# Triangular factors made beside the first bisection pass, the recurrent layer in one block, and the batch-normalised layer merged with what precedes it

### Which function is being tuned?

```python
def _L0_gnn_ref(features, A, W1, b1, W2, b2):
    ...
    _, U = jnp.linalg.eigh(L_norm)
    agg = jnp.einsum('mn,bnd->bmd', U.T, features)
    h = jax.nn.relu(agg @ W1 + b1)
    out = h @ W2 + b2
    return jnp.einsum('nm,bmd->bnd', U, out)
def _L1_gnn_ref(x, adj, Wg0, bg0, Wg1, bg1, Wih, Whh, bih, bhh):
    h = jax.nn.relu(jnp.einsum('ts,bsh->bth', adj, x @ Wg0 + bg0))
    h = jax.nn.relu(jnp.einsum('ts,bsh->bth', adj, h @ Wg1 + bg1))
    for p in range(1, MAX_SKIP + 1):     # MAX_SKIP = 4
        nw = Tv // p
        wins = h[:, :nw * p, :].reshape(Bv * nw, p, Hd)
        last = _lstm_last(Wih[p - 1], Whh[p - 1], bih[p - 1], bhh[p - 1], wins)
        idx = jnp.arange(nw) * p + (p - 1)
        h = h.at[:, idx, :].set(last.reshape(Bv, nw, Hd))
    return h
def _L2_gnn_ref(features, A, W1, b1, g1, be1, W2, b2, g2, be2):
    ...
    agg = jnp.einsum('nm,bmd->bnd', A_hat, features)
    h = jax.nn.relu(_batchnorm(agg.reshape(-1, d) @ W1.T + b1, g1, be1))
    return _batchnorm(h @ W2.T + b2, g2, be2).reshape(b, n, -1)
for layer in (L0, L1, L2, L3):           # L3 is causal attention
    x = x + layer(jnp.maximum(_layernorm(x, axis=-1), 0.0))
```

### What does the change do?

The factors T are made during sweep 0, one of 22 steps in each of its blocks 2 to 23: a step is four to ten matmuls into the PSUM bank that was free and one ACT copy out of it. The product T is left where tau was. DVE's first operation of a block of the sweeps (all five) waits for `rescale` only, and no longer for the last row of the block before. `back_transform` only applies the groups: it turns V between its matmuls, subtracts tile by tile as each product comes, and shares the copies with ACT. The recurrent layer is one block without loops, in which a chunk waits for its own predecessors. `batchnorm_layers` turns and adds the recurrent result, takes the layer norm in groups of four batches and aggregates in one block; its loops are unrolled, and H is read in place without POOL's staging copy.

```diff
+FACTOR_STEPS=22
+FACTOR_START=2
...
+                pool.wait_ge(factor_sb,2)
+                nc.gpsimd.affine_select(out=M[0][:],in_=M[0][:],compare_op=ALU.is_gt,fill=0.0,base=0,pattern=[[0,NT],[1,P]],channel_multiplier=-1).then_inc(masked,1)
...
+                def factor(i):
+
+                    if i>0: pe.wait_ge(factor_sb,i)
+                    q,part=divmod(i-1,3)
+                    if i==0:
+                        for b in range(NT):
+                            ins=nc.tensor.matmul(F[:,b:b+1],tau[0:1,b*P:(b+1)*P],ident[0:1,0:1],start=True,stop=True)
+                    elif i==1:
+                        for b in range(NT):
+                            for t in range(b,NT):
+                                ins=nc.tensor.matmul(Fb(b),V[:,t,b*P:(b+1)*P],V[:,t,b*P:(b+1)*P],start=t==b,stop=t==NT-1)
+                    elif i==2:
+                        pe.wait_ge(masked,1)
+                        for b in range(NT):
+                            ins=nc.tensor.transpose(Fb(b),M[0][:,b,:],ident[:])
+                    elif i==3:
+                        for b in range(NT):
+                            nc.tensor.matmul(Fb(b),ident[:],MT[0][:,b,:],start=True,stop=False)
+                            ins=nc.tensor.matmul(Fb(b),ident[:],ident[:],start=False,stop=True)
+                    else:
+                        o=(q-1)%2
+                        for b in range(NT):
+                            if part==0: ins=nc.tensor.matmul(Fb(b),MT[o][:,b,:],M[o][:,b,:],start=True,stop=True)
+                            if part==1: ins=nc.tensor.matmul(Fb(b),M[o][:,b,:],MT[o][:,b,:],start=True,stop=True)
+                            if part==2:
+                                nc.tensor.matmul(Fb(b),ident[:],TT[o][:,b,:],start=True,stop=False)
+                                ins=nc.tensor.matmul(Fb(b),M[1-o][:,b,:],TT[o][:,b,:],start=False,stop=True)
+                    ins.then_inc(factor_ps,1)
...
+                        if s==0 and 0<=h-FACTOR_START<FACTOR_STEPS: factor(h-FACTOR_START)
...
+                def factor(i):
+
+                    act.wait_ge(factor_ps,i+1)
...
+                    if i==1 or i==FACTOR_STEPS-1:
+                        if i==1: act.wait_ge(factor_sb,1)
+                        else: act.wait_ge(tcol_sb,1)
+                        for b in range(NT):
+                            out=M[0][:,b,:] if i==1 else tau[:,b*P:(b+1)*P]
+                            ins=nc.scalar.activation(out,Fb(b),ACT.Copy,scale=tcol[:,1 if i==1 else 0,b:b+1])
+                        ins.then_inc(factor_sb,1)
+                        return
+                    if i==2: out=MT[0]
+                    elif i==3: out=TT[0]
+                    else: out=(M,MT,TT)[part][q%2]
+                    nc.scalar.copy(out[:].rearrange("p b c -> p (b c)"),F[:]).then_inc(factor_sb,1)
...
+                        if s==0 and 0<=h-FACTOR_START<FACTOR_STEPS: factor(h-FACTOR_START)
                     squares(BLOCKS-1)
+                    if s==0: act.wait_ge(factor_sb,FACTOR_STEPS)
...
-                            v.wait_ge(swp,max(p_at,sc_at))
+                            v.wait_ge(swp,sc_at)
                             r.inc(nc.vector.scalar_tensor_tensor(out=older[:],in0=poly[:,(h-1)%2,BLK-1],scalar=SIGN_BIAS,in1=sc[:],op0=ALU.add,op1=ALU.mult))
...
-                for b in range(NT):
-                    for t in range(NT):
-                        ins=nc.tensor.transpose(psum[b][:,t*P:(t+1)*P],V[:,t,b*P:(b+1)*P],ident[:])
-                    n.inc(ins)
-                    for t in range(b,NT):
-                        ins=nc.tensor.matmul(psum[4][:,b*P:(b+1)*P],V[:,t,b*P:(b+1)*P],V[:,t,b*P:(b+1)*P],start=t==b,stop=t==NT-1)
-                    n.inc(ins)
-                    n.inc(nc.tensor.matmul(psum[5][:,b:b+1],tau[0:1,b*P:(b+1)*P],ident[0:1,0:1],start=True,stop=True))
...
-                for q in range(1,7):
-                    o=(q-1)%2
-                    pe.wait_ge(dv,base+3*(q-1))
-                    for b in range(NT):
-                        nc.tensor.matmul(psum[0][:,b*P:(b+1)*P],MT[o][:,b,:],M[o][:,b,:],start=True,stop=True)
-                    for b in range(NT):
-                        ins=nc.tensor.matmul(psum[1][:,b*P:(b+1)*P],M[o][:,b,:],MT[o][:,b,:],start=True,stop=True)
-                    n.inc(ins)
-                    pe.wait_ge(dv,base+3*(q-1)+2)
-                    for b in range(NT):
-                        ins=nc.tensor.matmul(psum[2][:,b*P:(b+1)*P],M[1-o][:,b,:],TT[o][:,b,:],start=True,stop=True)
-                    n.inc(ins)
-                base+=18
                 for x,b in enumerate(reversed(range(NT))):
-                    pe.wait_ge(dv,base+NT+3*x)
+                    if x: pe.wait_ge(u_sb,done_with(x))
                     for t in range(b,NT):
                         ins=nc.tensor.matmul(psum[3][:],V[:,t,b*P:(b+1)*P],U[:,t,:],start=t==b,stop=t==NT-1)
-                    n.inc(ins)
-                    pe.wait_ge(dv,base+NT+3*x+1)
-                    n.inc(nc.tensor.matmul(psum[7][:],TT[0][:,b,:],W[:],start=True,stop=True))
-                    pe.wait_ge(dv,base+NT+3*x+2)
+                    ins.then_inc(w_ps,1)
+                    if x>=2: pe.wait_ge(vt_sb,x-1)
                     for t in range(b,NT):
-                        ins=nc.tensor.matmul(psum[t if t<3 else 4][:],VT[:,b,t*P:(t+1)*P],W2[:],start=True,stop=True)
-                    n.inc(ins)
-                pe.wait_ge(dv,base+4*NT)
+                        ins=nc.tensor.transpose(TURN[x%2][:,t*P:(t+1)*P],V[:,t,b*P:(b+1)*P],ident[:])
+                    ins.then_inc(vt_ps,1)
+                    pe.wait_ge(w_sb,x+1)
+                    nc.tensor.matmul(psum[7][:],TT[:,b*P:(b+1)*P],W[:],start=True,stop=True).then_inc(w2_ps,1)
+                    pe.wait_ge(w2_sb,x+1); pe.wait_ge(vt_sb,x+1)
+                    for t in range(b,NT):
+                        nc.tensor.matmul(CHANGE[t][:],VT[:,b,t*P:(t+1)*P],W2[:],start=True,stop=True).then_inc(up_ps,1)
+                pe.wait_ge(u_sb,done_with(NT)); pe.wait_ge(vt_sb,NT)
...
+            @block.scalar
+            def _(act):
+                for x,b in enumerate(reversed(range(NT))):
+                    act.wait_ge(vt_ps,x+1)
+                    nc.scalar.copy(VT[:,b,b*P:N],TURN[x%2][:,b*P:N]).then_inc(vt_sb,1)
+                for t in (1,3):
+                    act.wait_ge(ut_ps,t+1)
+                    nc.scalar.copy(UT[:,t,:],(psum[5],psum[6],psum[3],psum[7])[t][:]).then_inc(ut_sb,1)
+                act.wait_ge(ut_sb,2)
...
                 for x,b in enumerate(reversed(range(NT))):
-                    v.wait_ge(ps,p0+3*x+1)
-                    link(nc.vector.tensor_copy(W[:],psum[3][:]))
-                    v.wait_ge(ps,p0+3*x+2)
-                    link(nc.vector.tensor_copy(W2[:],psum[7][:]))
-                    v.wait_ge(ps,p0+3*x+3)
-                    for t in range(b,NT):
-                        ins=nc.vector.tensor_tensor(U[:,t,:],U[:,t,:],psum[t if t<3 else 4][:],ALU.subtract)
-                        if t<NT-1: ll.inc(ins); v.wait_ge(loc,ll.at())
-                    link(ins)
-                for t in range(NT):
-                    v.wait_ge(ps,p0+3*NT+t+1)
-                    link(nc.vector.tensor_copy(UT[:,t,:],psum[5 if t==3 else t][:]))
+                    v.wait_ge(w_ps,x+1)
+                    if x: v.wait_ge(w2_ps,x)
+                    nc.vector.tensor_copy(W[:],psum[3][:]).then_inc(w_sb,1)
+                    v.wait_ge(w2_ps,x+1)
+                    if x: v.wait_ge(up_ps,done_with(x))
+                    nc.vector.tensor_copy(W2[:],psum[7][:]).then_inc(w2_sb,1)
+                    for k,t in enumerate(range(b,NT)):
+                        v.wait_ge(up_ps,done_with(x)+k+1)
+                        nc.vector.tensor_tensor(U[:,t,:],U[:,t,:],CHANGE[t][:],ALU.subtract).then_inc(u_sb,1)
+                for t in (0,2):
+                    v.wait_ge(ut_ps,t+1)
+                    nc.vector.tensor_copy(UT[:,t,:],(psum[5],psum[6],psum[3],psum[7])[t][:]).then_inc(loc,1)
+                v.wait_ge(loc,2)
...
-def lstm_pass(nc, sem, psum, p, HT, WihT, WhhT, gate_bias):
...
+def recurrent_layer(nc, sem, psum, HT, WihT, WhhT, gate_bias):
...
+    steps=[(p,j,s,u) for p in range(1,MAX_SKIP+1) for j in range(B//batches(p)//2) for s in range(p) for u in range(2)]
...
+                for n,(p,j,s,u) in enumerate(steps):
+                    if u: continue
+                    for v_ in range(2):
+                        q=n+v_
+                        if q>=2: pe.wait_ge(gates_sb,q-1)
+                        if s==0 and outs_needed(p,2*j+v_): pe.wait_ge(outd,outs_needed(p,2*j+v_))
+                        for g in GATES:
+                            if s==0 and g==F_: continue
+                            ins=nc.tensor.matmul(shaped(p,bank(p,v_,g)),WihT[:,(p-1)*4+g,:],nodes(p,2*j+v_,s),start=True,stop=s==0)
+                            if s==0: ins.then_inc(gates_ps,2 if g==G else 1)
```

(138 more changed lines are left out.)

222 lines of the change are left out of this document (72 added, 150 removed).

### What does the profiler show before the change?

One profiled execution on the slowest core, in us unless ns is written; L12 is line 12 of the kernel. 1 busy time (PEld: TensorE's weight loads), 2 busy tenths in 40 slices (PEclk: granted clock), 3 DMA queues, 4 the chain that ended last, 5 costly groups with the idle time before them and its releaser, 6 DMA issues. The chain is left out here.

```text
span 5156.1 us, 58802 instructions
## 1 busy us (share of the span) xinstructions
PE 3458.6 (67%) x10754; PEld 2181.0 (42%) x10777; DVE 3826.3 (74%) x24187; ACT 1601.7 (31%) x5460; POOL 31.9 (1%) x50
## 2 busy tenths in 40 slices
PE   4777777777777678866666664420479977885667
PEld 3555555666655577742222222210334423322334
DVE  7988889998999999988999999999543122214444
ACT  2444443333333333323222220000023253324454
POOL 0000000000000000000000000000000000000000
PEclk6555555555555555567887786655589989997889
DMA  0000000000000000000000000000200000000000
GB/s 9 1 1 1 1 1 1 1 1 1 1 1 1 1 1 1 1 1 1 1 1 1 1 1 1 1 0 0 56 0 1 1 0 0 0 0 0 0 14 19
DMA packets 14132, 15.86 MB, mean 3 GB/s; under 512 B 571, under 2 KB 10214, under 8 KB 13798
## 3 DMA queue, kind: packets, MB, share of 16 engines
q1 hardware_dynamic: 13798, 12.48, 0.9%
HBM read 8.28 MB, written 4.19 MB: 2 GB/s over the span
## 5 line engine op out<-in xcount | busy, mean ns | idle before, releaser
L231 PE MATMUL ps<-dot_parts,ones 128*128 128x2 f32 x766 | 224.6, 363 | 355.1 <-DVE dot_parts L407 354.0
L211 PE MATMUL ps<-ident,vectors 128*128 128x128 f32 x1148 | 344.3, 438 | 125.7 <-DVE vectors L460 125.7
L231 PEld LDWEIGHTS ps<-dot_parts,ones 128*128 128x128 f32 x766 | 192.0, 311 | 542.1 <-DVE dot_parts L407 541.5
L1518 PE MATMUL ps<-h_features,WihT 128*128 x504 | 295.6, 747 | 49.9 <-ACT gates_skip L1549 27.2
L599 ACT ACTIVATE sturm_signs<-sturm_products,sign_bias 128x576 bf16<-128x576 f32 x160 | 123.9, 775 | 613.2 <-DVE products_mark L624 613.2
L277 ACT ACTIVATE refl<-ps,tiny 128x1 f32<-128x1 f32 x511 | 133.4, 261 | 520.7 <-PE ps L221 340.0
L356 DVE CUSTOM_DVE_ANT_0 products<-ps,UT 128x511 f32<-128x511 f32 (+58 forms) x589 | 257.8, 479 | 34.8 <-PE ps L211 31.1
L356 DVE CUSTOM_DVE_ANT_0 products<-ps,U 128x499 f32<-128x499 f32 (+62 forms) x559 | 240.0, 471 | 26.6 <-PE ps L211 23.1
L211 PEld LDWEIGHTS ps<-ident,vectors 128*128 128x128 f32 x1148 | 191.7, 213 | 158.6 <-DVE vectors L460 158.1
L291 ACT ACTIVATE vectors<-WihT,refl 128x4 f32<-128x4 f32 (+2 forms) x383 | 115.0, 300 | 430.3 <-DVE refl L413 376.7
L679 DVE TENSOR_TENSOR sturm_products<-x_times_p,e_times_p 128x64 f32<-128x64 f32 x1120 | 244.2, 218 | 0.0
(11 more groups left out here) (520 smaller groups left out, 9274.2 us busy)
## 6 DMA issues: line engine op xcount, KB each, us to landing
out_dram<-x SPq DMA_DIRECT2D x16, 256.0 KB, 2.3
adj<-in_adj_dram SPq DMA_DIRECT2D x1, 1024.0 KB, 5.2
l2w_in<-in_L_gnn_W_dram SPq DMA_DIRECT2D x2, 128.0 KB
Wqkv<-in_L_gnn_Wqkv_dram SPq DMA_DIRECT2D x1, 192.0 KB
L_gnn_W<-in_L_gnn_W_dram SPq DMA_DIRECT2D x2, 64.0 KB
L_gnn_Wg<-in_L_gnn_Wg_dram SPq DMA_DIRECT2D x2, 64.0 KB
x<-in_x_dram SPq DMA_DIRECT2D x4, 0.5 KB
L_gnn_Wo<-in_L_gnn_Wo_dram SPq DMA_DIRECT2D x1, 64.0 KB
```

The source lines that it names most:

```text
L211: ins=nc.tensor.transpose(XR[:,t*P:(t+1)*P],XG[:,t,X_:X_+1].broadcast_to([P,P]),ident[:])
L231: nc.tensor.matmul(dots(m),ones[:],dp[:],start=True,stop=True).then_inc(dot_ps,1)
L1518: ins=nc.tensor.matmul(shaped(bank(u,g)),WihT[:,(p-1)*4+g,:],nodes(j*2+u,s),start=True,stop=s==0)
```

### How fast was the old version?

| what | value |
|---|---|
| median of 3 runs | 5159.02 us (5157.84 to 5159.4) |
| profiled execution, its own time | 5158.07 us |
| its span | 5156.1 us |
| PE, PE loads, DVE, ACT busy | 3458.6, 2181.0, 3826.3, 1601.7 us |
| mean granted TensorE clock | 0.675 |

### What was predicted before the run?

Stages follow one another, so each change sets the end; DVE bounds the first sweep, PE the recurrent layer. Minus 60, 20, 34 and 38 sum to minus 152 us, near 5007 us, 8 times in 10 between 4975 and 5045.

### Faster or slower?

| | before | after |
|---|---|---|
| median (lowest to highest), us | 5159.21 (5157.84 to 5160.01) | 4974.48 (4973.88 to 4976.17) |
| profiled execution, its span | 5158.07, 5156.1 | 4973.88, 4972.2 |
| mean granted TensorE clock | 0.675 | 0.682 |

What follows compares the result with a forecast made beforehand.

Steps and rivals of the forecast that it cites:

- The factors: Back transform: T's 64 us move into sweep 0, where DVE loses 0 to 5 us; net minus 60 with the applying.
- The applying: Back transform: keeps its 52 us chain; finer subtractions and shared copies save about 5, taken back by PE starting at half clock.
- The sweeps: Block ends of the five sweeps: each of 31 x 5 gains 0.13 us from the earlier start, minus 20.
- The recurrent layer: PE-bound, 430 of 542 us: 21.1 us at pass ends, part of 27.2 for gates and table loads go; minus 34.
- The merged block: Adding, norms, aggregation, 145 us: one block takes 107 (PE 85, transposes some 10, about 12 before first norms); minus 38.
- The slower side: Lower TensorE clock throughout recurrent layer and merged block: matmuls grow by some 350 us, kernel about 5350; chance of slower 0.02.

### Why the kernel became 185 us faster, and where the forecast of 152 fell short

The main cause: stages and meetings of all engines, in which engines had stood idle or waited for each other, went from the path. Three of them make 113.8 of the 184.7 us: the triangular factors T of the back transform (53.5), the adding of the recurrent result and its norms, which PE had sat through (38.9), and the three ends of blocks between the window lengths of the recurrent layer (21.4). The largest piece is T. With the factors put back at the head of their block and all else as in the new kernel, the time was 5028.0 us against 4974.5: 53.5 us. They took 57.6 us there, PE and DVE waiting for each other; beside the first sweep, where DVE is the bound, the same product costs 0.4 us (sweep 0: 175.7 us with T, 175.3 without). The other three parts, each put back alone, cost 46.2 us (recurrent layer in four looped blocks), 38.9 us (adding, norms and aggregation in blocks of their own) and 20.3 us (the wait for the last row of a block in the sweeps). These four make 158.9. The applying of the groups and the turning of V were not undone alone: the traces put 9.8 and 2.7 us on them, and 3.7 on the six rounds that make T, which had run at a lower granted clock in the kernel before (0.57) than they did when put back (0.68). The rest, about 10 us, was not traced to a cause. The kernel before took 2.5 us less beside these runs than beside the new kernel; if the new kernel would have too, each of the four differences is that much too small, and nothing is left.

The measured 4974.5 us lies half a microsecond below the range of 4975 to 5045 us that the forecast gave 8 chances in 10. Of the 32.7 us that the forecast fell short, the traces put 13 on the back transform, 11 on the recurrent layer, 1 on the merged block and 5.5 outside these stages. The first two share a fault: the time that PE needs for the same matmuls was taken as fixed, or as growing, and it fell, by 5.2 us in the applying of the groups and by 9.8 in the recurrent layer.

**The factors, forecast -60 (64 us moved for up to 5 lost in the sweep): right, and a little better.** T and the turning of V took 63.9 us at the head of the block. T alone, put back there, took 57.6, and beside the sweep it costs 0.4. The turning of V was not moved to the sweep but between the matmuls of the applying. Of the sweep, the argument held: DVE's busy time stayed (157.39 and 157.55 us). The work beside it was put too high, at 25 to 35 us more on PE and 15 on ACT: PE's busy time rose by 12 us, at a granted clock of 0.90 instead of 0.81, and ACT's by 11.5. The work is 22 steps, where the forecast counted 21.

**The applying, forecast to keep its chain of 52 us: wrong.** The first matmul to the last copy took 50.4 us and takes 40.6. The forecast allowed 5 us for the finer subtractions and shared copies and gave them back to a PE that starts at a low clock. The gain was 10, and nothing was given back: the stage ran at a granted clock of 0.83, where it had been 0.78, and with T made directly ahead of it, it took 40.2 us at 0.86. In the kernel before all the subtractions of a group ran in one piece behind its last product, as this row of its timeline shows (four of them, after 3.86 us in which DVE sat idle):

```profile
3770.52 2.85 DVE L1085 TENSOR_TENSOR U<-U,ps 128x512 f32<-128x512 f32 x4 [3.86 <-PE ps L1043]
```

In the kernel after each starts when its own product is there:

```profile
3658.93 0.69 DVE L1099 TENSOR_TENSOR U<-U,ps 128x512 f32<-128x512 f32 x1 [1.22 <-PE ps L1072]
3659.79 0.69 DVE L1099 TENSOR_TENSOR U<-U,ps 128x512 f32<-128x512 f32 x1 [0.17 <-PE ps L1072]
```

The two start 0.86 us apart, as the products come, and each lasts 0.69: each is done before the next product comes, and only the last of a group is left for the end. From the start of one group's first product to the next, groups of one to four tiles gained 0.2, 2.1, 1.7 and 4.1 us, and the final turning and copying of U 1.8. PE's idle time in the stage fell from 15.4 to 8.6 us. Its busy time fell from 35.1 to 32.0 though it now holds the turning of V too (2.1 us), so the other 64 matmul instructions, the same as before, took 5.2 us less. What share the subtractions, the turning and the shared copies have in the 10 us was not taken apart.

**The sweeps, forecast -20 (0.13 us at each of 155 block ends): right.** First to last mark went from 800.3 to 780.3 us, the step at a block's end from 0.33 to 0.19 us; with the wait put back the kernel took 4994.8 us, 20.3 more, and each of the five sweeps was 4.0 or 4.1 us longer. In this stage, where DVE is busy for nine tenths of the time, the few waits left on it were worth their full length.

**The recurrent layer, forecast -34: the waits right, the matmuls' own time left out.** The layer shrank by 45.3 us, and put back alone it costs 46.2. The forecast took PE's 430 us of matmuls in it as fixed and counted waits only: 21 us for the ends of blocks between window lengths, and 13 for gates and the ACT table load of each loop turn. The windows from the first matmul to the last output, before and after, in the order PE, PEld, DVE, ACT, POOL, clock:

```profile
4118.38:4658.74 540.36, 430.06 (x792) 165.67 (x792) 127.26 (x216) 220.83 (x368) 0.00 (x0) 0.91 0.00 0
```

```profile
4022.06:4517.17 495.11, 420.27 (x792) 161.95 (x792) 125.57 (x216) 208.83 (x361) 0.00 (x0) 0.94 0.00 0
```

PE's idle time fell by 35.5 us, from 110.3 to 74.8: by 20.0 behind its sequencer, where 21 were forecast, and by 14.2 for the gates, where 13 were. The step that failed is the term put at nothing: the same 792 matmul instructions took 9.8 us less, at a granted clock of 0.94 instead of 0.91. That term is not steady: PE was busy for 426.5 us in the looped layer put back, and for 415.0 to 417.0 in three other kernels with the new layer. What sets the clock inside the layer stays open.

By what each change costs when undone, the three ends of blocks are 21.4 us (5001.7 us with one unrolled block for each window length against 4980.4 in a single block, pairs kept apart in both), the loops 18.9 by the medians (5020.7 against 5001.7 us) and 14.1 by the profiled spans, and the overlap of neighbouring pairs, which only a single chain of steps allows, 5.9 (4980.4 against 4974.5 us). That the ends of blocks cost just what was read from the idle time behind PE's sequencer is partly luck: between the two traces the layer differs by 22.6 us, of which 14.0 are idle time of PE and 8.5 its busy time (422.0 and 413.5 us). Most of the loops' cost lies in the first pass, which turns eight times and where ACT is busy for 58 of 74 us: from its first output to its last it took 64.8 us with the loop and 54.0 without, 1.6 us a turn, and 1283 ns of each turn are the table load; in the passes of lengths 2, 3 and 4 the loops cost 1.4, 1.2 and 0.2 us. The load was not taken out alone. The Trainium skill, ScalarE activation tables: per-element evaluation and per-set limits, section Table sets in the compiler and the runtime, says that the compiler places table loads per block, and the trace agrees as far as the first pass goes: eight loads for eight turns of its loop, where the layer without loops has one. The loops of the other three lengths had none.

**The merged block, forecast -38: right.** It was put at 107 us and took 106.5 (before 145.8), and taken apart again it costs 38.9 us. The forecast added 12 us before the first aggregation to 95 of PE's work. The first aggregation starts 11.7 us after the block's first transpose (13.6 after the recurrent layer's last output), and PE is busy for 94.8 of the 106 us, at a clock of 0.93. Before, it was busy for 100.7 of 145, at 0.78. PE's idle time fell from 44.3 to 11.2 us; most of what went is the one piece of 34.7 us in which PE waited for the norms of all batches. Some 2 of the 38.9 us belong to the loops of the batch-normalised layer's second half, which were undone with it.

**The slower side, a clock at its lower level (1.2 GHz) in the recurrent layer and the merged block throughout, did not come.** The granted clock was 0.91 to 1.00 of 2.4 GHz in the passes of the four window lengths and 0.93 in the merged block up to the first statistics.

### What carries over to other kernels?

Look for a stage in which two engines wait for each other, and for a stage bounded by a third engine that has the inputs early; if the order of the data allows it, cut the first into single steps between the blocks of the second, and it costs almost nothing (57.6 us for 0.4). Where a short pass ends in a meeting of all engines only to start the next one on the same buffers, count the end itself (7 us each here) and what a loop's turn brings with it (a table load of 1.3 us in each of eight turns) before the finer order of the work (6 us). In a chain of products and subtractions, give each tile its own signal before you call the chain fixed: here, with shared copies and another place for the turning, that took 10 us from 50, though the share of each was not measured. And in a forecast, do not take the matmuls' own time as fixed where the order of the work changes: the same matmuls of the recurrent layer took 413 to 430 us in the eight kernels of this case.

### What did the runs show of the hardware that was not expected?

- Less idle time did not make the recurrent layer's matmuls cheaper. With neighbouring pairs kept apart, windows of length 3 ran at a granted clock of 0.97, PE busy for 122.9 of 147 us; with pairs overlapping, at 0.91, PE busy for 131.4 of 152 us. The same 304 matmul instructions held PE for 123.4 us apart and for 131.1 or 131.2 in four kernels with the overlap. Waiting for the gates took 11.6 us less over the whole layer. Without the overlap the three other kernels took 125.4 to 128.5 us for these matmuls, so the difference is 3 to 8 us. A full clock is 2.4 GHz; both values are means between it and the 1.2 GHz level, and what decides between them inside the stretch stays open.
- More small matmuls raised the clock of the sweep: 0.81 without T, 0.90 with it, in the same 176 us. With T, PE held 503 matmul instructions in place of 259, and its busy time grew by 13.5 us only (110.67 to 124.17).
- The matmuls of T are cheaper among other work than alone. 48 matmul instructions of T by M took 9.3 us beside the sweep (275 ns each on average), at a granted clock of 0.90, where groups of 48 of the same shape took 10.6 to 12.5 us (390 to 442 ns each) in the stage where PE and DVE wait for each other, at 0.61.
